# A decoder layer with eight experts: computing every expert on every row, or sorting the rows by expert first

## What was changed

Feed-forward work leaves the pipeline as it was. After routing a batch, its rows are given places: two matmul products with a triangular matrix and with ones (`rank`) count the rows of each expert ahead of each row, and GpSimd scatters each row twice, by four indirect DMAs for a batch, to the regions of its experts in DRAM (`place`). A region has 17 slots of 256 rows. A tile is 256 rows of one expert; 39 tiles cover 8192 row copies whatever the routing. The fullest region is picked for the next tile (`pick`). SyncE loads the tile's rows and the 1 MB of its expert's split weights, which now lie in DRAM (`fetch`), and stores its result over its rows (`finish`). Of the tiles 23 are known to be full before the last batch, and run in iterations 6 to 17; 16 (`TAIL`) run after the pipeline (`rest`). At last GpSimd gathers the two results of each row, four indirect DMAs for a batch, and VectorE mixes them and does the last layer norm (`gather`, `mix`, `scale_ffn`).

```diff
+TILE = 256
+PER = B + 1
+WROW = 4 * F
+NT = 2 * B * T // TILE + E - 1
+RSLOT = 4
+def tiles_known(b):
+    return NT if b == B - 1 else max(0, -(-(2 * T * (b + 1) - E * (TILE - 1)) // TILE))
+def tiles_of(b):
+    return range(tiles_known(b - 1) if b else 0, tiles_known(b))
+def tiles_in(i):
+    b = i - 3
+    return list(tiles_of(b)) if 0 <= b < B - 1 else []
+TAIL = list(tiles_of(B - 1))
...
         def schedule(step, i):
...
-            old("up", 0), mid("transpose_y"), mid("context"), mid("project_out"), mid("norm_self")
...
-            old("silu", 14), old("up", 15), new("split_max"), old("silu", 15), old("add", 3)
+            old("route_weights"), tile(0, "turn")
+
+            prepare(0), mid("transpose_y"), mid("context"), mid("project_out"), mid("norm_self")
+            tile(0, "up", 0), tile(0, "silu", 0), old("rank"), prepare(1), mid("split_context")
+            mid("scale_self"), old("place"), tile(0, "up", 1), prepare(2), new("stack_k")
+            tile(0, "silu", 1), mid("stack_context"), mid("transpose_x1"), prepare(3)
+            new("stack_q"), mid("project_q"), mid("split_xq"), tile(0, "down"), tile(0, "finish"), prepare(4)
+            new("maximum", 0), new("maximum", 1), tile(1, "turn"), prepare(5)
+            new("bias_x"), mid("stack_xq"), new("maximum", 2), tile(1, "up", 0), tile(1, "silu", 0)
+            new("maximum", 3), prepare(6), mid("maximum_x", 0)
+            new("maximum", 4), tile(1, "up", 1), tile(1, "silu", 1)
+            mid("maximum_x", 1), new("maximum", 5), tile(1, "down"), tile(1, "finish")
+            mid("split_max_x"), new("maximum", 6), new("maximum", 7), prepare(7), new("split_max")
+            old("pick")
+            for j in tiles_in(i + 1):
+                step("fetch")(j)
+
+        def rest(step):
+
+            step("fetch")(TAIL[0])
+            step("fetch")(TAIL[1])
+            step("turn")(TAIL[0])
+            step("weigh")()
+            for j in TAIL:
+                if j + 2 < NT:
+                    step("fetch")(j + 2)
+                for h in range(2):
+                    step("up")(j, h)
+                    step("silu")(j, h)
+                if j + 1 < NT:
+                    step("turn")(j + 1)
+                if j > TAIL[0]:
+                    step("down")(j - 1)
+                    step("finish")(j - 1)
+            step("down")(NT - 1)
+            step("finish")(NT - 1)
+            for b in range(B + 1):
+                if b < B:
+                    step("gather")(b)
+                    step("mix")(b)
+                if b > 0:
+                    step("scale_ffn")(b - 1)
...
+            def fetch(j):
+
+                b = next(n for n in range(B) if j in tiles_of(n))
+                s = j % RSLOT
+                if j == 0:
+                    sp.wait_ge(w_stored, 16 * E)
+                sp.wait_ge(pick_ready, j + 1)
+                sp.wait_ge(rows_sent, 64 * (b + 1))
+                n = sp.value_load(picked[:, :].bitcast(U8)[0:1, 4 * j:4 * j + 1], min_val=0, max_val=E * PER - 1)
+                tile_at[j] = n
+                if j >= RSLOT:
+                    sp.wait_ge(turned_ps, j - RSLOT + 1)
+                sp.dma_start(xg[:, s, :, :], row_tiles[n]).then_inc(row_loaded[s], 16)
+                if j >= RSLOT:
+                    sp.wait_ge(down_ps, j - RSLOT + 1)
+                sp.dma_start(wb[:, s, :].bitcast(FP32), w_table[(n * 241) >> 12]).then_inc(weight_loaded[s], 16)
+
+            def finish(j):
+
+                sp.wait_ge(tile_out, j + 1)
+                sp.dma_start(row_tiles[tile_at[j]], y_rows[:, j % 2, :, :]).then_inc(y_stored[j % 2], 16)
...
+            def place(b):
+
+                pool.wait_ge(rank_ps, b + 1)
+                pool.tensor_tensor(members[:, :, :], members[:, :, :], member[:, :, :],
+                                   ALU.add).then_inc(members_ready, 1)
+                pool.wait_ge(slots_ready, b + 1)
+                if b == 0:
+                    pool.wait_ge(s_zero_rows, 16 * NU)
+                else:
+                    pool.wait_ge(rows_sent, 64 * b)
+                for c in range(C):
+                    for k in range(2):
+                        pool.indirect_dma_start(
+                            out=rows_dram[:, :],
+                            out_offset=bass.IndirectOffsetOnAxis(ap=slots_all[:, b, c, k:k + 1], axis=0),
+                            in_=x2_all[:, b, c, :], in_offset=None).then_inc(rows_sent, 16)
...
+            def gather(b):
+
+                if b == 0:
+                    pool.wait_ge(y_stored[0], 16 * ((NT + 1) // 2))
+                    pool.wait_ge(y_stored[1], 16 * (NT // 2))
+                if b >= 2:
+                    pool.wait_ge(ffn_resid, C * (b - 1))
+                for c in range(C):
+                    for k in range(2):
+                        pool.indirect_dma_start(
+                            out=y_got[:, b % 2, c, k, :], out_offset=None, in_=rows_dram[:, :],
+                            in_offset=bass.IndirectOffsetOnAxis(ap=slots_all[:, b, c, k:k + 1], axis=0),
+                        ).then_inc(y_fetched[b % 2], 16)
...
+            def mix(b):
+
+                s = b % 2
+                if b == 0:
+                    dve.wait_ge(w_ready, 1)
+                dve.wait_ge(y_fetched[s], 64 * (b // 2 + 1))
+                if b >= 2:
+                    dve.wait_ge(norm["ffn"]["out"], C * (b - 1))
+                for c in range(C):
+                    nc.vector.scalar_tensor_tensor(r_ffn[:, s, c, :], y_got[:, s, c, 0, :], w_all[:, b, c, 0:1],
+                                                   x2_all[:, b, c, :], ALU.mult, ALU.add).then_inc(mixed, 1)
+                for c in range(C):
+                    dve.wait_ge(mixed, C * b + c + 1)
+                    nc.vector.scalar_tensor_tensor(r_ffn[:, s, c, :], y_got[:, s, c, 1, :], w_all[:, b, c, 1:2],
+                                                   r_ffn[:, s, c, :], ALU.mult, ALU.add).then_inc(ffn_resid, 1)
+                dve.wait_ge(ffn_resid, C * b + C)
                 layer_norm("ffn", b)
...
             def project_x(b):
                 pe.wait_ge(x_loaded, 16 * b + 16)
-                if not (isinstance(b, int) and b < 3):
-                    pe.wait_ge(prod_done, E * (b - 3) + 5)
-                elif b > 0:
-                    pe.wait_ge(s_wf, NPREP if b == 1 else NU)
+                if b in (1, 2):
+                    pe.wait_ge(s_wf, NPREP * b)
+                elif tiles_in(b - 1):
+                    pe.wait_ge(tile_out, tiles_in(b - 1)[-1] + 1)
                 transposes(U, lambda c: x_sb[:, c, :], identf[:, :], xT_ps)
...
+            def up(j, h):
...
+                at = tile_banks(j)[1 + h]
                 for k in range(2):
+                    q = P * (2 * h + k)
+                    for n, (w, v) in enumerate(((0, xh), (0, xl), (F, xh))):
+                        mm = nc.tensor.matmul(at[:, TILE * k:TILE * k + TILE], wb[:, s, w + q:w + q + P], v[:, j % 2, :],
                                               start=(n == 0), stop=(n == 2))
                 mm.then_inc(up_ps, 1)
+            def down(j):
+
+                s = j % RSLOT
+                pe.wait_ge(silu_done, 2 * j + 2)
+                pe.wait_ge(h_lo_ready, 2 * j + 2)
...
+                at = tile_banks(j)[3]
+                for c in range(C):
+                    for n, h in enumerate((h_hi, h_lo)):
+                        for f in range(FC):
+                            first = TILE * (f % 2) + P * c
+                            mm = nc.tensor.matmul(at[:, 2 * D * c:2 * D * c + 2 * D],
+                                                  h[:, (2 * j + f // 2) % 4, first:first + P],
+                                                  wb[:, s, 2 * F + 2 * P * f:2 * F + 2 * P * f + 2 * P],
+                                                  start=(n == 0 and f == 0), stop=(n == 1 and f == FC - 1))
                 mm.then_inc(down_ps, 1)
```

More of the change, by code:

```diff
@@ L26 @@
 U32 = mybir.dt.uint32
+I32 = mybir.dt.int32
+U8 = mybir.dt.uint8
 ALU = mybir.AluOpType
@@ L50 @@
 NPREP = NU // 2
[L51 to L61, removed]
+TILE = 256
[3 more added lines that the diff above has]
+RSLOT = 4
+WIDE = TILE * 256
+def tiles_known(b):
[6 more added lines that the diff above has]
+TAIL = list(tiles_of(B - 1))
 def decoder_layer(nc, x, ctx_in, Wq, bq, Wk, bk, Wv, bv, Wp, bp, xw_q, xb_q, xw_k, xb_k, xw_v, xb_v,
@@ L223, in decoder_layer @@
[L223 to L230, removed]
+        hot_ready, member_ready, members_ready = sem("hot_ready"), sem("member_ready"), sem("members_ready")
+        rank_ps, placing, slots_ready = sem("rank_ps"), sem("placing"), sem("slots_ready")
+        key_ready, picking, pick_ready = sem("key_ready"), sem("picking"), sem("pick_ready")
+        rows_sent = sem("rows_sent")
+        row_loaded = [sem(f"rows{n}_loaded") for n in range(RSLOT)]
@@ new lines, in decoder_layer @@
+        weight_loaded = [sem(f"weights{n}_loaded") for n in range(RSLOT)]
```

(149 more changed lines are left out.)

329 lines of the change are left out of this document (158 added, 171 removed).

## What the kernel has to compute

```python
def _L0_ffn_ref(hidden_states, router_w, w1, w2, expert_scale):
    xf = hidden_states.reshape(-1, d)
    logits = xf @ router_w.T
    probs = jax.nn.softmax(logits, axis=-1)
    top_w, top_idx = jax.lax.top_k(probs, TOPK)          # TOPK = 2, E = 8
    top_w = jax.nn.softmax(top_w, axis=-1)
    combine = jnp.sum(jax.nn.one_hot(top_idx, E, dtype=xf.dtype) * top_w[..., None], axis=1)
    h = jax.nn.silu(jnp.einsum('td,efd->tef', xf, w1))
    y = jnp.einsum('tef,edf->ted', h, w2)
    y = y * expert_scale[None, :, None]
    out = jnp.einsum('te,ted->td', combine, y)
x = _layernorm(x + _L0_attn_ref(x, ...))
x = _layernorm(x + _L0_xattn_ref(x, ctx_1024, ...))
x = _layernorm(x + _L0_ffn_ref(x, ...))
```

## Where the time went without the edit

| | |
|---|---|
| time, median of 3 runs | 1048.52 us (1048.11 to 1050.35) |
| the profiled execution | 1045.31 us, span 1043.4 us |
| busy: TensorE, VectorE | 846.9 us (81%), 685.8 us (66%) |
| busy: ScalarE, GpSimd | 644.2 us (62%), 452.7 us (43%) |
| granted TensorE clock, mean | 0.947 |
| HBM read, written | 25.04 MB, 2.23 MB |
| chain that ended last | PE 43%, DVE 39%, ACT 7%, issue 7% |

### Profiler output for the unedited kernel

The page is one execution under the profiler, slowest core; times in us unless marked ns, Lnnn a source line. Parts: engine busy times, 40 slices in busy tenths (PEclk is TensorE's granted clock), DMA queues, the critical chain, the costliest instruction groups (busy, mean ns, idle before and its releaser), DMA issues.

```text
span 1043.4 us, 20687 instructions
## 1 busy us (share of the span) xinstructions
PE 846.9 (81%) x7864; PEld 657.2 (63%) x7864; DVE 685.8 (66%) x1598; ACT 644.2 (62%) x1121; POOL 452.7 (43%) x461
## 2 busy tenths in 40 slices
PE   3575788897878889887888988788897978888876
PEld 2252566766667676766667676666666666665765
DVE  2555676849576684958668494866858486675643
ACT  2253767566676747667675766667675666756753
POOL 3020453625363362626345262634536254551744
PEclk9696999899999999999999999999999989999999
DMA  5210100001010100101010010101001010100110
GB/s 106 65 42 10 41 11 22 27 10 47 12 41 16 42 7 10 47 11 41 16 41 8 10 47 10 47 11 41 15 2 46 11 47 10 42 11 2 48 46 6
DMA packets 23203, 29.39 MB, mean 28 GB/s; under 512 B 2233, under 2 KB 20033, under 8 KB 21057
## 3 DMA queue, kind: packets, MB, share of 16 engines
q1 hardware_dynamic: 23104, 28.07, 8.7%
HBM read 25.04 MB, written 2.23 MB: 26 GB/s over the span
## 4 chain that ended last, share of the span: by engine, by line
PE 43%; DVE 39%; ACT 7%; issue 7%; DMA 1%; POOL 1%; SPq 1%; DVEq 0%; POOLq 0%; ACTq 0%
PE U L1171 11%; DVE nmx L670 9%; PE R L981 6%; PE Y L995 5%; PE U L1158 3%; DVE acc L846 2%; PE Y L1158 2%; DVE xqs L311 2%; DVE kxs L317 2%; ACT L551 2%; DVE kxs L319 2%; DVE xqs L763 2%; PE R L925 2%; PE U L908 2%; DVE xqs L309 2%
## 5 line engine op out<-in xcount | busy, mean ns | idle before, releaser
L458 POOL TENSOR_TENSOR h_lo<-h_full,h_hi 128x512 fp32r<-128x512 f32 x256 | 330.3, 1308 | 168.2 <-ACT h_hi L591 166.8
L517 ACT ACTIVATE probs<-R 128x1024 f32<-128x1024 f32 x128 | 131.0, 1026 | 78.2 <-PE R L981 78.1
L670 DVE TENSOR_REDUCE nmx<-R 128x4 f32<-128x1024 f32 x128 | 152.3, 1214 | 12.1 <-PE R L954 12.1
L590 ACT ACTIVATE h_full<-Y 128x512 f32<-128x512 f32 x144 | 86.4, 600 | 103.3 <-PE Y L1158 102.9
L1171 PE MATMUL U<-h_hi,w_parts 128*128 128x256 f32 x896 | 139.6, 300 | 3.2 <-DVE prod L843 2.4
L1171 PEld LDWEIGHTS U<-h_hi,w_parts 128*128 128x128 f32 x896 | 119.0, 198 | 17.7 <-issue 16.2
L843 DVE TENSOR_TENSOR prod<-U,cw_bc 128x256 f32<-128x256 f32 x112 | 47.2, 422 | 95.9 <-PE U L1171 91.9
L1158 PE MATMUL Y<-x_hi,w_hi 128*128 128x256 f32 x288 | 91.9, 319 | 1.3 <-ACT h_hi L591 1.3
L981 PE MATMUL R<-qT_s,kT_s 64*128 64x256 bf16 x512 | 78.3, 278 | 11.0 <-DMA qT_s<-nmT 11.0
L590 ACT ACTIVATE h_full<-U 128x512 f32<-128x512 f32 x112 | 67.4, 602 | 31.8 <-PE U L1158 30.5
L591 ACT ACTIVATE h_hi<-Y 128x512 fp32r<-128x512 f32 x144 | 86.1, 598 | 0.0
(11 more groups left out here) (200 smaller groups left out, 1838.9 us busy)
## 6 DMA issues: line engine op xcount, KB each, us to landing
cw_bc<-cw_scratch SPq DMA_DIRECT2D x16, 1024.0 KB, 4.7
h_full<-in_L_ffn_w_dram SPq DMA_DIRECT2D x16, 256.0 KB, 3.0
x_sb<-in_x_dram SPq DMA_DIRECT2D x16, 128.0 KB, 2.1
out_dram<-x_out SPq DMA_DIRECT2D x16, 128.0 KB, 1.8
ctx_sb<-in_ctx_dram SPq DMA_DIRECT2D x32, 32.0 KB, 2.1
qT_s<-nmT SPq DMA_DIRECT2D x32, 12.0 KB
xqT_s<-x_nmT SPq DMA_DIRECT2D x32, 12.0 KB
cw_scratch<-cwT_sb SPq DMA_DIRECT2D x16, 8.0 KB
```

Source lines behind the costliest of these rows:

```text
L458: pool.tensor_tensor(h_lo[:, u % NSLOT, :], h_full[:, u % NFULL, :], h_hi[:, u % NSLOT, :].bitcast(FP32), ALU.subtract).then_inc(h_lo_read ...
L517: nc.scalar.activation(probs[:, q % 2, 1024 * (n % 2):1024 * (n % 2) + 1024], R[:, p:p + 2, :].rearrange("p a n -> p (a n)"), ACT.Exp, sca ...
L590: nc.scalar.activation(h_full[:, u % NFULL, :], hidden[:, :], ACT.Silu).then_inc(h_ready, 1)
L670: nc.vector.tensor_reduce(nmx[:, c, :, 2 * hg:2 * hg + 2], R[:, p:p + 2, :].rearrange("p a (g s) -> p a g s", g=2), AX.X, ALU.max, negate= ...
```

## Forecast, written ahead of the run

The pipeline was taken as a chain handed between engines, not one full engine. Batch 15 normalized at 840 us, then serial 40, 15, 88, 90 and 3 us, sum to 1076; predicted 1075 us, 1015 to 1130 us 8 times in 10.

## On the chip

Change in run time: +19.5%.

| | before | after |
|---|---|---|
| time, median | 1049.43 us (1048.11 to 1050.72, 4 runs) | 1254.6 us (1250.46 to 1257.46, 4 runs) |
| span of the profiled execution | 1043.4 us | 1248.7 us |
| TensorE busy, granted clock | 846.9 us, 0.947 | 698.7 us, 0.741 |

The ratio is 1.1952, 95% interval 1.1912 to 1.1992.

A forecast was written before the change was run, and what follows sets the result against it.

The forecast's parts named there:

- 48 us for an iteration without tiles: Pipeline iterations holding no tile: 48 us each, three of them counted before batch 15 is normalized.
- 53 us for an iteration with two tiles: Pipeline iterations holding two tiles: 53 us each against 48 us without tiles, eleven counted before batch 15.
- Three costs: In two-tile iterations: single bank turning rows, up, down in order; scatter between Silu halves; next x behind 2 MB of weights.
- a row with a clock of 0.81: Batch 0 to 1 before the change: 52.0 us without expert work, at granted clock 0.81, used as evidence for the period.
- 61 and 52 us for the first two batches: Pipeline start: 61 us to batch 0's normalization, then 52 us to batch 1's, as before the change.
- 236 us predicted: Serial tail after batch 15's normalization: 236 us, where it took 87 us before.
- predicted 55: After batch 15's normalization: 40 us to end attention and routing, 15 us for ranks, scatter and first fetch.
- predicted 88: Behind the pipeline: 16 tail tiles of 28 matmuls at about 5.5 us each, 88 us.
- predicted 93: After the tail tiles: 90 us for gathers issued by GpSimd, with 3 us at the end.
- 90 had been estimated: Gathers at the end: 64 indirect DMAs at 1.4 us, estimated between 0.70 and 2.1 us, make 90 us.
- 3 had been taken: After the gathers, to the end of the kernel: 3 us.
- The way to the other side: Tiles hide in pipeline waits, period 48 us throughout, indirect DMA 1.0 us: 995 us in all; faster given 0.32.

## Looking back

### Why the prediction had the side right and the size wrong

The kernel went from 1049.4 to 1254.6 us. The prediction said slower, at 1075 us, with a range that ended at 1130.

**The main cause.** The change took most matmuls off TensorE, but they were worth only 12 of the 60 us of a batch, and it put what is left of the expert work in three places where it holds everything: between the attention steps, in a row of tiles behind the pipeline, and in gathers behind those. Spans: the part of the run between the normalizations of batch 0 and batch 15 took 895.2 us before and 899.9 after, and what follows batch 15 grew from 86.9 to 272.7 us. With all 39 tiles run behind the pipeline instead, that part was 738.5 us (73.3 to 811.9) and the rest 337.2 us, at 1150.8 us in all. So without tiles the pipeline gives back 157 us, less than the 250 us that tiles, first fetch and gathers then cost in series. With TensorE's waits filled with unused matmuls as well it gave back 202 us, still less than the 251 us behind it. As the change places its tiles, even that gain is used up, by waits within each iteration, and the longer end, 186 us, is most of the 205 us that were lost.

**Right: taking all expert work out is worth only some 12 us a batch to the pipeline, if nothing else is done.** The prediction took 48 us for an iteration without tiles, from the 52.0 us that an iteration with weight preparation took before. Batches 1 to 4 took 48.8 us each, and 48.6 us with no tile at all in the pipeline. The rest is attention, routing and scatters, handed from engine to engine, with no engine busy over 65% of the time.

**The step that failed: 53 us for an iteration with two tiles.** The prediction counted eleven of them; the eleven periods from batch 4 to batch 15 took 63.3 us each (64.6 us for the nine that held two tiles), and that is 113 us of the 180 us by which the time was missed. Three costs had been named beside it and priced too low, 5 us for all: one bank that serves a tile's steps in turn, the scatters between two Silu halves, and the next x behind the weights. The last two were waits made by an order alone. The next x was asked for behind 2.25 MB of rows and weights and TensorE stood 6.05 us for it; with x asked for first, the kernel took 1178.2 us and the period fell by 6.1 us. Four scatters stood on GpSimd between the two low parts that the first tile's down product needs, and TensorE stood 3.88 us; with them behind it as well, the kernel took 1118.4 us and the period fell by 5.2 us more, to 52.0 us, close to the 53 predicted. That is more than the wait alone: the sixteen products behind it took 2.13 us at a granted clock of 1.00, where behind the wait they had taken 3.42 to 3.76 us at 0.50 to 0.58. What the one bank costs was not tried alone; with both orders changed, nine periods of two tiles took 52.3 us each against 48.4 us for the same nine without tiles, which leaves 3.9 us for this bank and all else that two tiles add, at a somewhat higher clock. The profiled execution with x asked for first was 10 us over that kernel's median, so the split between the two edits is rough; their sum, 11.3 us a period, does not rest on it.

On the first of these the Trainium skill, in "DMA: Bandwidth & Descriptors", section "Queues, rings and completion order", states that on each DMA engine descriptors are consumed in ring order. The trace agrees: x, asked for last, landed 7.5 us after its issue and 0.3 us after the second tile's weights, against 2.1 us from issue to landing before.

**Not in the prediction: TensorE's clock.** Between batches 4 and 15 TensorE was busy 85% of the time before and 62% after, and its granted clock fell from 0.96 to 0.78, a mix of its two levels, 1.2 and 2.4 GHz. Sixteen matmuls of the self-attention values took 1.93 us at the lower level and 1.07 at the higher. The prediction had a row with a clock of 0.81 and gave it no price. Fillers, matmuls whose results nobody reads, put into TensorE's waits for low parts and for x, brought the clock from 0.78 to 0.85, the period down by 2.4 us, and the time to 1220.8 us. With no tile in the pipeline, fillers brought it from 0.73 to 0.94, the period from 48.6 to 45.3 us and the time from 1150.8 to 1108.6 us. So the pipeline without tiles takes 45 us at nearly the clock of before, and expert work was worth 15 us a batch, of which the lower clock took 3 back. Each kernel with fillers was executed once.

**The start, mis-sized by 20 us.** The prediction kept 61 and 52 us for the first two batches; they took 76.2 and 57.1. In the first 76.2 us the DMA engines are busy 65% of the time at 231 GB/s, where it was 33% at 72 GB/s: 17 MB of zeros and the 8 MB weight table now go out, over the first batches, on the queue that loads weights and x. A load of 256 KB of expert weights took 9.1 us where it took 3.0, and one wait of TensorE for rows of score maxima took 13.1 us, where none took over 3 us before. This is read from the traces; it wasn't tried alone.

**The end, 236 us predicted, 272.7 measured.** Of it, 83 us go by before the first tail tile is fetched (predicted 55): the last two tiles inside the pipeline ran at half clock, the second of them 13.6 us behind the first, and the fetch stands behind them. Fetch to last store took 89 us (predicted 88). That agreement is luck: a tile took 4.4 us from the first store to the last, not 5.5, and some 20 us ahead of the first store had no term of their own. In these 20 us VectorE's sixteen picks, 10 us, stood ahead of the low part of the first tile's rows, for which TensorE waited 6.1 us. The gathers took 101 us (predicted 93). From the first gather's start to the last one's end it was 90.5 us, where 90 had been estimated, by luck again: an indirect DMA costs GpSimd 0.95 us and 0.30 us between two, 1.25 us and not 1.4, but a power of 0.7 us for each batch stands between them and had been left out. (The lower end of that estimate, 0.70 us, was not GpSimd's smallest operation in the trace of before: its casts took 0.61 us.) From the last gather's end to the end of the span it took 10 us, where 3 had been taken. With half as many gathers the kernel took 1219.2 us, and the stretch from the first gather's start to the last one's 55.2 us instead of 89.6, so GpSimd's issuing is what bounds it.

The Trainium skill, in "DMA: Bandwidth & Descriptors", section "Specifications", gives about 1 us to the first byte of a DMA issued by GpSimd. No run here shows the first byte by itself; the trace has 2.6 us from issue to landing for a gather, and 1.25 us from one issue to the next.

**The way to the other side** was 995 us, with tiles hidden in the waits and 1.0 us an indirect DMA. As the change orders its steps the tiles don't hide: one costs the pipeline 8.5 us. With the two orders changed they mostly do, at 2.0 us each, less than half of the 4.4 us that one costs behind the pipeline. Yet that kernel took 1118.4 us, the least of those with tiles inside the pipeline and 69 us over the time before: batch 0 to batch 15 is 117 us shorter than before, but the start is 15 us longer and the end 261 us against 87.

Still open: the 83 us between batch 15 and the first tail fetch were read from the trace alone, and the zeros were not moved or left out in any run.

### What to carry to other kernels

Before taking work off an engine, find an iteration in the trace that already lacks it: that tells the gain better than the work's busy share does (here 8 of 60 us read from such an iteration, which had other work of its own, and 12 measured). Then list what becomes serial behind the loop, and give each piece its engine's price. Work moved between the steps of a latency-bound chain costs its waits: look at every in-order queue that it enters (loads behind bulk loads, a scatter between two halves) before you judge it by its matmuls; two reorderings here were worth 136 us.

### What the runs showed of the hardware

- An indirect DMA of 128 rows of 512 B costs GpSimd 0.95 us in most cases and up to 1.2, and the next starts 0.30 us later, for scatters and gathers alike; it lands after 2.2 us (scatter) and 2.6 us (gather). The profile's sums are close: 64 scatters 64.1 us, 64 gathers 62.7 us.
- The 1 MB of one expert's weights landed in a median of 6.9 us while others ran beside it; over 172 us of tiles alone the DMA engines moved 270 GB/s at 81% busy, and the tiles kept 4.5 us each.
- Adding work to TensorE made a kernel 42 us faster (1150.8 to 1108.6 us, one execution each): 112 unused matmuls in each iteration held the granted clock at 0.94 where it had been 0.73.

```profile
L580 POOL DMA_INDIRECT rows_dram<-x_all,slots_all x64 | 64.1, 1002 | 36.1 <-DVE slots_all L987 21.3
...
L602 POOL DMA_INDIRECT y_got<-rows_dram,slots_all x64 | 62.7, 979 | 22.7 <-issue 17.4
```

These two groups are from the page of the kernel after: line, count, busy and mean in ns, idle time before.
